# Regrouping the plain fp32 matmuls of a Mamba-2 layer among its split fp32r matmuls

### Which function is being tuned?

```python
zxbcdt = hidden_states @ in_proj_w.T                  # gate (z), x, B, C, dt
xBC = silu(causal_depthwise_conv4(xBC) + conv_b)
xs, Adt = x * dt[..., None], A * dt                   # dt after softplus; in chunks
A_cumsum = jnp.cumsum(Ac, axis=-1);  L = jnp.exp(segment_sum(Ac))
Gm = jnp.einsum('bcihn,bcjhn->bhcij', C, B)           # scores
Y_diag = jnp.einsum('bhcij,bcjhd->bcihd', Gm * L, xs) # diagonal product
states = jnp.einsum('bckhn,bhck,bckhd->bchdn', B, decay_states, xs)
...                                                   # states carried from chunk to chunk
Y_off = jnp.einsum('bckhn,bchdn,bhck->bckhd', C, states, state_decay)  # inter-chunk product
y = (Y_diag + Y_off + D * x) * silu(gate)
var = jnp.mean(yg * yg, axis=-1, keepdims=True)       # over the 1024 channels of a group
y = yg * rsqrt(var + EPS) * norm_w
return y @ out_proj_w.T
```

### What was edited?

z is projected in one piece between the states and the inter-chunk product. The column sums stand ahead of all output tiles. The scores follow the turn of B directly and go to ps_n in place of ps_t, so that they no longer wait for the copy of the turned B; VectorE multiplies them by the mask right after that copy, ahead of the next low part of y.

```diff
--- before.py
+++ after.py
@@ -674,11 +674,11 @@
                     eng.tensor_copy(b_nat[:, half * CPB:(half + 1) * CPB, :],
                                     ps_t[:, half, :].rearrange("p (c n) -> p c n", c=CPB)).then_inc(b_kept, 1)
 
-            def keep_g(n):
+            def keep_g(n, src):
                 for half in range(2):
                     dve.wait_ge(g_done, n * 2 + half + 1)
                     eng.tensor_tensor(g_T[:, half * HALF:(half + 1) * HALF].rearrange("p (c n) -> p c n", c=CPB),
-                                      ps_t[:, half, :].rearrange("p (c n) -> p c n", c=CPB),
+                                      src[:, half, :].rearrange("p (c n) -> p c n", c=CPB),
                                       mask[:, :].unsqueeze(1).to_broadcast([P, CPB, CH]), ALU.mult).then_inc(g_kept, 1)
 
 
@@ -714,7 +714,7 @@
                 if i == 4:
                     keep_b(0)
                 if i == 5:
-                    keep_g(0)
+                    keep_g(0, ps_t)
 
             with dve.Fori(0, GROUPS) as g:
                 with dve.Fori(0, PPG // 2) as pp:
@@ -810,8 +810,7 @@
                                                      in1=acc[:, t, :], op0=ALU.mult, op1=ALU.add).then_inc(tile_added, 1)
                     if j == 2 * TURN_AT + 1:
                         keep_b(g + 1)
-                    if j == 2 * TURN_AT + 3:
-                        keep_g(g + 1)
+                        keep_g(g + 1, ps_n)
 
         @block.tensor
         def _(pe):
@@ -841,13 +840,12 @@
                         ins = eng.transpose(ps_t[:, half, k * P:(k + 1) * P], b_T[:, c * CH:(c + 1) * CH], ident[:, :])
                     ins.then_inc(b_turned, 1)
 
-            def scores_bc(n):
+            def scores_bc(dst):
 
                 for half in range(2):
-                    pe.wait_ge(b_kept, n * 2 + half + 1)
                     for k in range(CPB):
                         c = half * CPB + k
-                        ins = eng.matmul(ps_t[:, half, k * P:(k + 1) * P], b_T[:, c * CH:(c + 1) * CH],
+                        ins = eng.matmul(dst[:, half, k * P:(k + 1) * P], b_T[:, c * CH:(c + 1) * CH],
                                          c_T[:, c * CH:(c + 1) * CH], start=True, stop=True)
                     ins.then_inc(g_done, 1)
 
@@ -915,7 +913,8 @@
                     pe.wait_ge(conv_done, 3)
                     turn_b(0)
                 if i == 6:
-                    scores_bc(0)
+                    pe.wait_ge(b_kept, 2)
+                    scores_bc(ps_t)
 
             with pe.Fori(0, GROUPS) as g:
                 with pe.Fori(0, PPG // 2) as pp:
@@ -953,14 +952,13 @@
                         new_states(range(CPB))
                         pe.wait_ge(xs_ready, q * 2 + 2)
                         new_states(range(CPB, NCH - 1))
-                        project(ps_t, 0, slot_no(g, p), (0,))
+                        project(ps_t, 0, slot_no(g, p))
 
                         pe.wait_ge(s_step, q * 13 + 13)
                         for c in range(1, NCH):
                             ins = eng.matmul(fn[:, c * CH:(c + 1) * CH], st[:, c - 1, :], c_T[:, c * CH:(c + 1) * CH],
                                              start=True, stop=True)
                         ins.then_inc(yoff_done, 1)
-                        project(ps_t, 0, slot_no(g, p), (1,))
 
                         pe.wait_ge(m_ready, q * 2 + 2)
                         pe.wait_ge(res_added, START + q + 1)
@@ -977,24 +975,22 @@
                 project(ps_t, 0, slot_no(g, PPG))
                 project(ps_n, 1, slot_no(g, PPG), (1,))
 
+                pe.wait_ge(sq_added, START + g * PPG + PPG)
+                pe.wait_ge(res_added, START + g * PPG + PPG + 1)
+                for t in range(8):
+                    ins = eng.matmul(ps_y[:, 0, t:t + 1], sqs[:, t * P:(t + 1) * P], ones[:, 0:1], start=True, stop=True)
+                ins.then_inc(sq_done, 1)
+
                 pe.wait_ge(taps, conv_no(g, PPG) * 6)
                 pe.wait_ge(wo_lo_ready, START + g * PPG + PPG)
                 for i in range(8):
-                    if i == 1:
-
-                        pe.wait_ge(sq_added, START + g * PPG + PPG)
-                        pe.wait_ge(res_added, START + g * PPG + PPG + 1)
-                        for t in range(8):
-                            ins = eng.matmul(ps_y[:, 0, t:t + 1], sqs[:, t * P:(t + 1) * P], ones[:, 0:1], start=True, stop=True)
-                        ins.then_inc(sq_done, 1)
                     if i >= 2:
                         pe.wait_ge(tile_added, START + g * 8 + i - 1)
 
                     if i == TURN_AT:
                         pe.wait_ge(conv_done, conv_no(g, PPG) + 2)
                         turn_b(g + 1)
-                    if i == TURN_AT + 1:
-                        scores_bc(g + 1)
+                        scores_bc(ps_n)
                     n = 0
                     for half in range(2):
                         pe.wait_ge(y_lo_ready, START + g * HH + 2 * i + half + 1)
```

### What does the profiler show before the change?

The page is one execution under the profiler, slowest core; times in us unless marked ns, Lnnn a source line. Parts: engine busy times, 40 slices in busy tenths (PEclk is TensorE's granted clock), DMA queues, the critical chain, the costliest instruction groups (busy, mean ns, idle before and its releaser), DMA issues.

```text
span 1684.9 us, 33695 instructions
## 1 busy us (share of the span) xinstructions
PE 1629.1 (97%) x9952; PEld 1382.8 (82%) x9952; DVE 1259.8 (75%) x2261; ACT 1018.0 (60%) x2002; POOL 811.7 (48%) x510
## 2 busy tenths in 40 slices
PE   3599999999999999999999999999999999999999
PEld 3488888888888888888888888888888888888887
DVE  4778875788748886588757887488865887578873
ACT  3537763677627774477636776277744776367751
POOL 2906662267605674066613675056730666136750
PEclk9699999999999999999999999999999999999999
DMA  5153432235213442034312342134420343123411
GB/s 162 31 144 105 125 88 48 57 103 123 60 37 95 111 110 65 18 106 121 88 47 62 98 132 58 31 98 108 115 59 22 105 121 86 47 62 98 132 42 50
DMA packets 96653, 141.98 MB, mean 84 GB/s; under 512 B 36096, under 2 KB 36096, under 8 KB 96512
## 3 DMA queue, kind: packets, MB, share of 16 engines
q1 hardware_dynamic: 96640, 141.82, 31.4%
HBM read 136.43 MB, written 5.34 MB: 84 GB/s over the span
## 4 chain that ended last, share of the span: by engine, by line
PE 92%; DVE 4%; SPq 1%; DMA 1%; ACT 1%; issue 1%; POOL 0%; DVEq 0%; ACTq 0%; POOLq 0%
PE ps L831 44%; PE ps L1004 21%; PE ps L971 7%; PE ps L960 6%; PE ps L947 6%; PE ps L935 4%; PE ps L885 1%; DVE y_lo L790 1%; PE ps L850 1%; DMA xT<-q_scale_dram 1%; PE ps L988 1%; DVE b_T L614 1%; SPq L216 1%; DVE em L667 1%; PE ps L841 0%
## 5 line engine op out<-in xcount | busy, mean ns | idle before, releaser
L307 POOL TENSOR_TENSOR w_lo<-w_raw,w_hi 128x512 fp32r<-128x512 f32 x150 | 196.4, 1312 | 689.5 <-ACT w_hi L401 668.3
L831 PE MATMUL ps<-xn_hi,w_hi 128*128 128x512 f32 x1184 | 482.2, 407 | 20.7 <-POOL w_lo L307 20.7
L831 PE MATMUL ps<-xn_hi,w_lo 128*128 128x512 f32 x1184 | 463.9, 392 | 0.0
L831 PE MATMUL ps<-xn_lo,w_hi 128*128 128x512 f32 x1184 | 462.5, 391 | 0.0
L513 ACT ACTIVATE ps<-rows,vec 128x128 f32<-128x128 f32 x1024 | 308.9, 353 | 76.7 <-DVE ys L778 45.4
L614 DVE SCALAR_TENSOR_TENSOR xT<-ps,cpar,xT 128x512 f32<-128x512 f32 (+3 forms) x390 | 291.3, 747 | 9.2
L831 PEld LDWEIGHTS ps<-xn_hi,w_hi 128*128 128x128 f32 x1184 | 223.7, 189 | 62.4 <-issue 22.8
L831 PEld LDWEIGHTS ps<-xn_hi,w_lo 128*128 128x128 f32 x1184 | 223.0, 188 | 49.4
L831 PEld LDWEIGHTS ps<-xn_lo,w_hi 128*128 128x128 f32 x1184 | 224.1, 189 | 40.3
L790 DVE TENSOR_TENSOR y_lo<-ys,y_hi 128x512 fp32r<-128x512 f32 x128 | 105.5, 829 | 167.0 <-ACT y_hi L553 167.0
L553 ACT ACTIVATE y_hi<-ys 128x512 fp32r<-128x512 f32 x128 | 78.9, 628 | 220.5 <-PE ps L1004 219.7
(11 more groups left out here) (144 smaller groups left out, 2389.7 us busy)
## 6 DMA issues: line engine op xcount, KB each, us to landing
w_raw<-w_in_dram SPq DMA_DIRECT2D x150, 256.0 KB, 3.4
yoff<-exp_cumsum SPq DMA_DIRECT2D x128, 224.0 KB, 3.6
rows<-cumsum_rows SPq DMA_DIRECT2D x64, 256.0 KB, 3.8
wo_raw<-w_out_dram SPq DMA_DIRECT2D x64, 256.0 KB, 2.6
rows<-cumsum_rows SPq DMA_DIRECT2D x64, 192.0 KB, 3.9
rows<-cumsum_rows SPq DMA_DIRECT2D x64, 128.0 KB, 3.9
rows<-cumsum_rows SPq DMA_DIRECT2D x64, 64.0 KB, 4.1
pair_vectors<-ys SPq DMA_DIRECT2D x1, 2112.0 KB, 7.7
```

The source lines that it names most:

```text
L307: eng.tensor_tensor(w_lo[slot][:, :], w_raw[slot][:, :], w_hi[slot][:, :].bitcast(F32), ALU.subtract).then_inc(lo_ready[slot], 1)
L831: ins = eng.matmul(dst[:, h, :], w[slot][:, kt * P:(kt + 1) * P], a[:, kt, h * HALF:(h + 1) * HALF], start=(kt == 0 and n == 0), stop=(kt ...
```

### How long did it take before?

| What | Value |
|---|---|
| median of three runs | 1687.32 us |
| profiled execution, its own time | 1686.69 us |
| its span | 1684.9 us |
| TensorE busy, share of the span | 1629.1 us, 97% |
| VectorE, ScalarE, GpSimd busy | 75%, 60%, 48% |
| chain that ended last, TensorE's share | 92% |
| granted TensorE clock, mean | 0.99 |
| masked decays of the second head (L743), in the pair around 1010 us | end at 1009.87 us |

### What did the forecast say?

The prediction took TensorE, busy for 97% of the span, to bound the kernel. Gains of 6 + 4 + 0.7 = 10.7 us were to bring 1687.3 us to about 1677; it gave 1677.0 us, between 1672.0 and 1684.5.

### Did it help?

Change in run time: +0.35%.

The change makes the kernel slower. Its median is 1692.11 us over seven runs (1691.25 to 1696.19) against 1686.73 us before, also over seven runs; the ratio is 1.0035, with a 95% interval of 1.0025 to 1.0045.

A forecast was written before the change was run, and what follows sets the result against it.

The forecast's parts named there:

- The term of 6 us: In pairs, 64 times: z uncut by the inter-chunk product saves one fp32 exit, 0.09 to 0.10 us each, about 6 us.
- The way to the other side: Diagonal product behind short fp32 passes: its weights' whole 0.35 us lateness shows, 17 us more, 1694 us; slower had chance 0.06.
- The term of 4 us: At group ends, 8 times: column sums fill TensorE's wait for the low part of y, 0.5 us each, about 4 us.
- Turn and scores together: At group ends, 8 times: turn and scores share one exit from fp32, 0.1 us each, below 1 us in all.
- The masked copy of the scores: At group ends: now ahead of a low part of y that was said to have 2 us to spare.

### Why was the prediction wrong?

The prediction was 1677 us, with a range that ended at 1684.5; measured were 1692.1 us, slower than before and not faster. It added up three gains: 6 us from z in one piece, by one return from plain fp32 to fp32r matmuls less in each of 64 pairs; 4 us from column sums that fill a wait at the end of each of eight groups; 0.7 us from turn and scores side by side. None of the three came out as time, and moving the column sums brought drops of the granted clock, for which it had no term.

**What made the kernel slower.** The column sums of the squares are 16 passes of one column each, 1.8 us in all, and the change puts them right behind a wait of 0.36 us at the end of the projections. In four of the eight groups of the profiled execution the granted clock then fell to its lower level in the first output tile: about eight matmuls started 0.43 us apart and not 0.23, which costs 1.3 us a group and 5.1 us in all. Moving only the column sums in the kernel before gave 1693.6 us, ratio 1.0039 (1.0026 to 1.0052), with five such drops. The change without this move took 1687.8 us, ratio 1.0003 (0.9994 to 1.0012), and had none. With the sums left in front but taken against 128 columns of ones, at the same length, the drops were gone and the kernel took 1688.6 us. Neither the wait nor the one-column passes did it alone: the kernel before waits longer at this place, 0.83 us beyond the usual pitch, and has the same passes between two tiles, and no group of its profile has a drop. The prediction had no term for the clock; it treated the column sums as 1.7 us that can stand anywhere.

The Trainium skill, in TensorE: Matmul & The Clock Gate, section "HAM oscillation — how this bites in real kernels", warns of the clock going down when TensorE idles in long gaps. Idleness is not what this trace shows: TensorE waited 0.36 us ahead of the column sums and is counted as busy through them and through the slow matmuls, so the page's advice on gaps would not have found this case.

**The exit from fp32 work was priced from one gap.** The prediction took 0.09 us for each return from plain fp32 to fp32r matmuls, since the second fp32r matmul starts 0.32 us behind the first where 0.22 is usual. But the first one starts early, 0.03 us behind the last fp32 pass. The 14 passes of the inter-chunk product run at 0.112 us each, 1.56 us in the chain of waits, and the fp32r matmul behind them started 1.48 us after the first pass. So 1.48 + 0.32 = 1.80 us stand against 1.56 + 0.23 = 1.79: an exit costs 0.01 us. z in one piece alone took 1687.9 us, ratio 1.0005 (0.9996 to 1.0015), and a pair lasted 17.05 us against 17.03. The term of 6 us was 0, with 1.0 us on the other side by the trace, too little for the runs to tell.

**The price that is real stayed where it was.** Going over to the diagonal product, whose weights are 64 wide, costs 0.09 us: 0.318 us behind the last z matmul, where 0.227 is the pitch, and 0.205 us behind the last inter-chunk pass, where 0.112 is. The change only exchanges one predecessor for the other. That is why the inter-chunk product seems to grow from 1.48 to 1.66 us: 0.08 us is the early start that it no longer gives, and 0.09 us the hand-over that z used to pay. The way to the other side that the prediction named, 0.26 us more at this place and 1694 us in all, did not occur; that 1694 lies near the measured 1692.1 is chance.

**The gain at the group's end was there and was given back.** The sums did fill the wait ahead of the first tile: the stretch from the first projection of B and C to the matmul behind the last went from 11.84 to 11.37 us, the 0.5 us that was predicted. Behind the first tile, though, the sums had been covering another wait. The low part of y for the second tile comes after the conv and silu of C and the high part, 0.53 us too late once the sums no longer stand there. The prediction looked at what the sums would fill and not at what they had been filling. That the move is worth nothing even without drops is shown by the kernel with 128 columns of ones: eight waits at the second tile, listed with up to 0.4 us each, and 1688.6 us, against 1687.8 us with the sums back between the tiles. The term of 4 us was 0 without the drops and a loss of some 5 us with them.

**Turn and scores together** rested on the same price of an exit. From the turn of B to the group's end 24.45 us became 24.47, so nothing was gained in eight groups where 0.7 us was forecast. The masked copy of the scores, which now stands ahead of a low part of y, brought TensorE no wait, as predicted.

### What carries over to other kernels?

Before work that fills time is moved, read both places: the wait that it would fill, and the wait that it is hiding where it stands. The price of a switch has to be taken from the last start of steady pitch before it to the first steady pitch behind it, not from the one gap that looks long. And a stretch of one-column matmuls is no neutral filler: here it kept the clock up between two dense tiles and lost it behind a wait, and widening it to 128 columns cost no time and took the drops away.

### What did the runs show of the hardware?

- The clock fell although TensorE never waited longer than about 0.36 us there: the pitch from the last projection to the first sum is 0.58 us, and 1.8 us of one-column passes follow. The same sums between two dense tiles brought no drop in any of the three profiles that have them there, and neither did a wait of 0.83 us straight ahead of a dense tile in these, nor sums of 128 columns at the same place as the one-column sums, with the same 0.112 us a pass.
- It falls in some groups only, four of eight in one kernel's profile and five of eight in another's with the sums at the same place, and always in the first output tile. The spread of the times goes with it: the changed kernel's runs go from 1691.3 us at a mean clock of 0.987 to 1696.2 us at 0.984. What decides whether a group is hit was not tried.
- The first pitch of fp32r matmuls behind fp32 work is 0.31 to 0.32 us. In the kernel before, about six more of up to 0.236 us follow behind the turn of x and about nine behind the chunk states, before the pitch settles at 0.227 us; behind the inter-chunk product it settled at once in 62 of 64 pairs. With z in one piece about ten follow behind the turn of x, and the first pitch there is 0.323 and not 0.313 us: that is the 0.03 us that x costs more. The cause stays open.
